# Register loads four at a time, one transfer per block of sorted rows, routing moved within the steps

## The edit

SyncE and TensorE take four numbers into registers with one instruction where each took them one at a time; TensorE takes those of the next group between the hidden layer and the transposes. A block comes with one transfer of 68 columns; before, its 64 channels came twice, side by side, and the transpose of 128 columns gave both copies. Now the transpose gives 64 partitions, and VectorE writes the low halves to the other 64 from there. In the attention's steps the first part of the routing stands one step earlier, where the logits are made; the place in the table is found earlier within its step. TensorE's transposes of the attended rows, gates and ranks stand in another order.

```diff
@@ SyncE
-        for e in range(E):
-            end = sp.value_load(total_i[0:1, e:e + 1], min_val=e * CAP, max_val=e * CAP + TOK)
-            sp.dma_start(x_d[bass.ds(end, BLK), :], pad[:, e, :]).then_inc(pads_stored, 16)
+        for e in range(0, E, 4):
+            _, ends = nc.values_load_multi_w_load_instructions(
+                total_i[0:1, e:e + 4], engines=[mybir.EngineType.SP], min_val=0, max_val=E * CAP - BLK,
...
+            for j in range(4):
+                sp.dma_start(x_d[bass.ds(ends[j], BLK), :], pad[:, e + j, :]).then_inc(pads_stored, 16)
...
+            _, starts_at = nc.values_load_multi_w_load_instructions(
+                first_i[0:1, g * GRP:(g + 1) * GRP], engines=[mybir.EngineType.SP], min_val=0,
...
             for j in range(GRP):
-                i = g * GRP + j
-                at_row = sp.value_load(first_i[0:1, i:i + 1], min_val=0, max_val=E * CAP + (SPARE - 1) * BLK)
-                rows = x_d[bass.ds(at_row, BLK), :]
-                sp.dma_start(xin[g % LOADS][:, j, C:C + XR], rows).then_inc(xb_loaded[g % LOADS], 16)
-                sp.dma_start(xin[g % LOADS][:, j, 0:C], rows[:, 0:C]).then_inc(xb_loaded[g % LOADS], 16)
+                sp.dma_start(xin[g % LOADS][:, j, :], x_d[bass.ds(starts_at[j], BLK), :]
+                             ).then_inc(xb_loaded[g % LOADS], 16)
@@ ScalarE, x_high
-            act.copy(xg[g % 2][:], ps[:, 0, :]).then_inc(xhi_sb, 1)
+            act.copy(xg[g % 2][0:C, :], ps[0:C, 0, :]).then_inc(xhi_sb, 1)
@@ TensorE, back, ranks and step
             if b >= 1:
-                pe.wait_ge(gate_sb, b - 1)
+                pe.wait_ge(h2_ready, b)
             if b >= 2:
-                pe.wait_ge(rank_sb, b - 2)
+                pe.wait_ge(rank_sb, b - 1)
...
-            pe.wait_ge(h2_ready, min(b + 3, NB))
             pe.wait_ge(gate_sb, b + 1)
...
                 values(b, par, 0)
                 scores(b, par, 2)
-            if tail:
-                back(b - 1)
+            if 0 <= b - 3 < NB:
+                ranks(b - 3)
             if here:
                 values(b, par, 1)
                 scores(b, par, 3)
+            if tail:
+                back(b - 1)
...
                 values(b, par, 2)
                 scores(b, par, 4)
+            if lag:
+                gates(b - 2)
+            if here:
                 values(b, par, 3)
                 scores(b, par, 5)
-            if 0 <= b - 3 < NB:
-                ranks(b - 3)
...
-            if lag:
-                gates(b - 2)
-            if here:
@@ TensorE, the groups
             for j in range(GRP):
-                last = nc.tensor.transpose(ps[:, 0, j * BLK:(j + 1) * BLK], xin[g % LOADS][:, j, 0:2 * C], ident[:])
+                last = nc.tensor.transpose(ps[0:C, 0, j * BLK:(j + 1) * BLK], xin[g % LOADS][:, j, 0:C], ident[:])
...
-        def expert_of(i):
-            return pe.value_load(expert_i[0:1, i:i + 1], min_val=0, max_val=E - 1)
+        def experts_of(g):
+            _, e = nc.values_load_multi_w_load_instructions(
+                expert_i[0:1, g * GRP:(g + 1) * GRP], engines=[mybir.EngineType.PE], min_val=0, max_val=E - 1,
...
-                e = expert_of(g * GRP + j)
+                e = chosen_by[g][j]
...
+        chosen_by = {0: experts_of(0)}
         for g in range(NG + 2):
             if g < NG:
                 hidden(g)
+            if g + 1 < NG:
+                chosen_by[g + 1] = experts_of(g + 1)
             if g + 1 < NG:
                 x_in(g + 1)
@@ VectorE, step
             if tail:
                 attended(b - 1)
...
             if late:
-                for part in range(0, 6):
-                    route(b - 3, part)
+                choose(b - 3)
+                place_rows(b - 3)
             if tail:
                 residual(b - 1)
-            if late:
-                for part in range(6, 11):
-                    route(b - 3, part)
-                choose(b - 3)
...
-            if late:
-                place_rows(b - 3)
+            if lag:
+                logits(b - 2)
+                for part in range(0, 3):
+                    route(b - 2, part)
             if b + 1 < NB:
                 query_lo(b + 1, 1 - par)
             if tail:
                 normed(b - 1)
-            if 0 <= b - 2 < NB:
-                logits(b - 2)
+            if lag:
+                for part in range(3, 11):
+                    route(b - 2, part)
@@ VectorE, x_low
-            low = xg[g % 2][C:128, :]
-            tt(low, ps[C:128, 0, :], low.bitcast(F32), ALU.subtract).then_inc(xlo_sb, 1)
+            tt(xg[g % 2][C:128, :], ps[0:C, 0, :], xg[g % 2][0:C, :].bitcast(F32), ALU.subtract).then_inc(xlo_sb, 1)
```

More of the change, by code:

```diff
@@ L181, in build @@
     place[0] = a_base
-    xin = [at(f"xin{k}", [BLK, GRP, C + XR]) for k in range(LOADS)]
+    xin = [at(f"xin{k}", [BLK, GRP, XR]) for k in range(LOADS)]
     xg = [at(f"xg{k}", [128, GRP * BLK], F32R) for k in range(2)]
@@ L310, in _ @@
         sp.wait_ge(total_ready, 1)
-        for e in range(E):
-            end = sp.value_load(total_i[0:1, e:e + 1], min_val=e * CAP, max_val=e * CAP + TOK)
-            sp.dma_start(x_d[bass.ds(end, BLK), :], pad[:, e, :]).then_inc(pads_stored, 16)
+        for e in range(0, E, 4):
+            _, ends = nc.values_load_multi_w_load_instructions(
+                total_i[0:1, e:e + 4], engines=[mybir.EngineType.SP], min_val=0, max_val=E * CAP - BLK,
+                skip_runtime_bounds_check_because="an expert has at most TOK rows of its CAP")
+            for j in range(4):
+                sp.dma_start(x_d[bass.ds(ends[j], BLK), :], pad[:, e + j, :]).then_inc(pads_stored, 16)
         sp.wait_ge(h2_stored, NB * 32)
@@ L323, in _ @@
                 sp.wait_ge(share_ready, g - LOADS + 1)
+            _, starts_at = nc.values_load_multi_w_load_instructions(
+                first_i[0:1, g * GRP:(g + 1) * GRP], engines=[mybir.EngineType.SP], min_val=0,
+                max_val=E * CAP + (SPARE - 1) * BLK, skip_runtime_bounds_check_because="the table's blocks lie in x_d")
             for j in range(GRP):
-                i = g * GRP + j
-                at_row = sp.value_load(first_i[0:1, i:i + 1], min_val=0, max_val=E * CAP + (SPARE - 1) * BLK)
-                rows = x_d[bass.ds(at_row, BLK), :]
-                sp.dma_start(xin[g % LOADS][:, j, C:C + XR], rows).then_inc(xb_loaded[g % LOADS], 16)
-                sp.dma_start(xin[g % LOADS][:, j, 0:C], rows[:, 0:C]).then_inc(xb_loaded[g % LOADS], 16)
+                sp.dma_start(xin[g % LOADS][:, j, :], x_d[bass.ds(starts_at[j], BLK), :]
+                             ).then_inc(xb_loaded[g % LOADS], 16)
         for k in range(STORES):
@@ L894, in x_in @@
         def x_in(g):
-            pe.wait_ge(xb_loaded[g % LOADS], (g // LOADS + 1) * GRP * 32)
+            pe.wait_ge(xb_loaded[g % LOADS], (g // LOADS + 1) * GRP * 16)
             if g:
@@ L898, in x_in @@
             for j in range(GRP):
-                last = nc.tensor.transpose(ps[:, 0, j * BLK:(j + 1) * BLK], xin[g % LOADS][:, j, 0:2 * C], ident[:])
+                last = nc.tensor.transpose(ps[0:C, 0, j * BLK:(j + 1) * BLK], xin[g % LOADS][:, j, 0:C], ident[:])
             last.then_inc(xg_ps, 1)
-        def expert_of(i):
-            return pe.value_load(expert_i[0:1, i:i + 1], min_val=0, max_val=E - 1)
+        def experts_of(g):
+            _, e = nc.values_load_multi_w_load_instructions(
+                expert_i[0:1, g * GRP:(g + 1) * GRP], engines=[mybir.EngineType.PE], min_val=0, max_val=E - 1,
+                skip_runtime_bounds_check_because="the table holds the numbers of experts")
+            return e
         def hidden(g):
@@ L1204, in step @@
         def step(b):
-            par, tail, late = b % 2, 0 <= b - 1 < NB, 0 <= b - 3 < NB
+            par, tail, lag, late = b % 2, 0 <= b - 1 < NB, 0 <= b - 2 < NB, 0 <= b - 3 < NB
             if tail:
                 attended(b - 1)
+            if b == 1:
+                var_a(2)
+                normed_a(2)
             if late:
-                for part in range(0, 6):
-                    route(b - 3, part)
+                choose(b - 3)
+                place_rows(b - 3)
             if tail:
                 residual(b - 1)
-            if late:
-                for part in range(6, 11):
-                    route(b - 3, part)
-                choose(b - 3)
             if b + 1 < NB:
                 key_lo(b + 1, 1 - par)
+            if b == 1:
+                var_a(NPAIR - 1)
             if tail:
                 variance(b - 1)
-            if late:
-                place_rows(b - 3)
+            if lag:
+                logits(b - 2)
+                for part in range(0, 3):
+                    route(b - 2, part)
             if b + 1 < NB:
@@ L1246, in _ @@
         pads()
[L1247 to L1251, removed]
+        for b in range(NB + 3):
             step(b)
@@ L1297, in shares @@
         def shares(g):
```

(4 more changed lines are left out.)

## The computation

```python
h = tok(x)                                   # softmax over 9 neighbours, tanh scores
n = layernorm(h); a = sigmoid((n @ q_weight) @ n.T)
h = h + a @ n
n = layernorm(h)
probs = softmax(n @ gate_w + gate_b)         # 16 experts, the best 2 kept and renormalised
out = h + sum_e share_e * ((silu(n @ w1[e]) * (n @ w2[e])) @ w3[e])
```

## The kernel as it stood

| | before |
|---|---|
| median of 3 runs | 580.26 us (579.85 to 581.83) |
| profiled execution | 580.29 us, span 578.5 us |
| mean granted clock of TensorE | 0.69 |
| PE busy | 381.4 us (66%) |
| PEld (weight loads) busy | 277.8 us (48%) |
| DVE (VectorE) busy | 252.6 us (44%) |
| POOL (GpSimd) busy | 270.8 us (47%) |
| ACT (ScalarE) busy | 165.0 us (29%) |
| SyncE's queue, from one block's transfers to the next, ahead of the first group | 1.57 us |
| idle of TensorE ahead of the blocks' matmuls, 374 to 540 us | 21.1 us, 17.1 us of it "issue" |

### One profiled run, no edit

How to read it: one execution, slowest core, us unless ns; L and a number is a source line. 1 busy time by engine, 2 the same in 40 slices (tenths; PEclk the granted TensorE clock), 3 DMA queues, 4 the chain that set the end, 5 groups by cost and what they waited for, 6 DMA issues and landing times.

```text
span 578.5 us, 7536 instructions
## 1 busy us (share of the span) xinstructions
PE 381.4 (66%) x1870; PEld 277.8 (48%) x1870; DVE 252.6 (44%) x726; ACT 165.0 (29%) x259; POOL 270.8 (47%) x263
## 2 busy tenths in 40 slices
PE   6766869859999999451000006897899889987800
PEld 5433557435666555341000004776677677776600
DVE  1869936634577777757000002333333333333205
ACT  0496644415554554100000002222222222222100
POOL 2000507451147777786777710255555555555540
PEclk9897965959999999855555555557655665567555
DMA  2490020201121221111341012222222222221028
GB/s 62 100 143 1 0 55 1 67 14 40 33 44 38 52 60 35 30 20 31 62 113 21 22 30 42 51 59 58 55 57 57 58 57 56 56 58 44 19 81 253
DMA packets 76955, 30.87 MB, mean 53 GB/s; under 512 B 68388, under 2 KB 72484, under 8 KB 76804
## 3 DMA queue, kind: packets, MB, share of 16 engines
q1 hardware_dynamic: 68784, 23.49, 19.1%
q0 software_dynamic: 7552, 6.84, 4.7%
q10 hardware_dynamic: 580, 0.07, 0.1%
HBM read 16.26 MB, written 10.96 MB: 47 GB/s over the span
## 4 chain that ended last, share of the span: by engine, by line
PE 47%; POOL 18%; issue 12%; DVE 9%; DMA 5%; SPq 4%; ACT 4%; POOLq 0%; DVEq 0%
POOL x_d L416 15%; PE ps L915 14%; PE ps L932 7%; PE ps L775 5%; PE ps L786 4%; PE ps L899 4%; PE ps L923 4%; PE ps L727 2%; DMA y<-y_d 2%; ACT th L472 2%; POOL y_d L430 2%; SPq L258 2%; PE ps L819 1%; SPq L260 1%; DMA xk<-in_x 1%
## 5 line engine op out<-in xcount | busy, mean ns | idle before, releaser
L430 POOL DMA_INDIRECT y_d<-yb,goes_to x108 | 103.4, 957 | 119.6 <-DVE yb L1317 94.3
L416 POOL DMA_INDIRECT x_d<-xrow,slot_i x112 | 119.8, 1069 | 36.3 <-issue 36.3
L1286 DVE TENSOR_TENSOR xg<-ps,xg 64x512 fp32r<-64x512 f32 x27 | 18.8, 695 | 178.4 <-ACT xg L606 178.4
L606 ACT CAST xg<-ps 128x512 fp32r<-128x512 f32 x27 | 15.8, 586 | 220.2 <-PE ps L899 220.2
L915 PE MATMUL ps<-w_hi,xg 128*128 x108 | 57.7, 534 | 28.7 <-issue 20.1
L899 PE MATMUL ps<-ident,xin 128*128 128x128 f32 x108 | 28.5, 420 | 71.4 <-DMA xin<-x_d 71.4
L542 ACT ACTIVATE att<-ps 108x744 f32<-108x744 f32 (+1 forms) x56 | 43.3, 789 | 66.9 <-PE ps L775 66.9
L899 PEld LDWEIGHTS ps<-ident,xin 128*128 128x128 f32 x108 | 21.6, 217 | 71.6 <-issue 71.6
L915 PEld LDWEIGHTS ps<-w_hi,xg 128*128 128x128 f32 x108 | 28.7, 265 | 55.3 <-issue 55.3
L786 PE MATMUL ps<-att,xs 108*64 108x372 f32 (+1 forms) x224 | 49.3, 529 | 8.4 <-DVE o_t L1120 8.2
L932 PE MATMUL ps<-w_s,prod_t 128*128 x216 | 52.6, 392 | 3.0 <-issue 2.0
(11 more groups left out here) (183 smaller groups left out, 617.5 us busy)
## 6 DMA issues: line engine op xcount, KB each, us to landing
xin<-x_d SPq DMA_DIRECT2D x108, 34.0 KB, 1.7
xin<-x_d SPq DMA_DIRECT2D x108, 32.0 KB, 1.8
xs<-xn_all SPq DMA_DIRECT2D x16, 189.0 KB
y<-y_d SPq DMA_DIRECT2D x6, 364.0 KB, 8.5
w_f<-in_L_ffn_w SPq DMA_DIRECT2D x4, 512.0 KB
x_d<-xrow,slot_i POOLq DMA_INDIRECT x112, 2.3
y_d<-yb,goes_to POOLq DMA_INDIRECT x108, 2.2
h<-h_d SPq DMA_DIRECT2D x1, 1484.0 KB, 8.5
```

What stands on the lines that cost most here:

```text
L416: nc.gpsimd.indirect_dma_start(x_d, bass.IndirectOffsetOnAxis(ap=slot_i[0:rows, b, k, t:t + 1], axis=0), xrow[0:rows, b, t, :], None).then ...
L430: nc.gpsimd.indirect_dma_start(y_d, bass.IndirectOffsetOnAxis(ap=goes_to[g % STORES][:, j:j + 1], axis=0), yb[g % STORES][:, j, :], None). ...
L1286: tt(low, ps[C:128, 0, :], low.bitcast(F32), ALU.subtract).then_inc(xlo_sb, 1)
```

## Measured

Run time went down by 11.7%.

The changed kernel takes 513.04 us (median of 4 runs, 512.29 to 513.36), before 580.25 us; the ratio is 0.8835, interval 0.8816 to 0.8855.

What follows compares the result with a forecast made beforehand. The prediction took TensorE to bound the 27 groups, with GpSimd next. It took 32 us off for the groups and about 3 us for the head, and forecast 543 us, range 519 to 566 us.

Steps and rivals of the forecast that it cites:

- the groups: The 27 groups behind the attention: TensorE's group falls from 7.2 to about 6.0 us, so 32 us go.
- the head: At the head of the groups' stage: four blocks at 1.57 us each become shorter, about 3 us more saved.
- the time of a block: TensorE's blocks in the groups: 0.74 us each at the low clock with one load per group, where now 0.88 us.
- the clock: TensorE in the groups: the present share of high clock stays, giving about 6.0 us a group.
- the attention: Routing beside the attention, up to the last scatter into x_d: only re-ordered, so nothing or a microsecond either way.
- The new wait of 0.5 us: TensorE in each group: one new wait of 0.5 us, counted in the 6.8 us a group at the low clock.
- GpSimd as the next bound: Scatters in the groups: if denser work holds the high clock, GpSimd bounds at about 5.1 us and 55 us go.
- SyncE's queue: Block transfers in the groups: the single transfer spares this queue, which doesn't bound the groups; no gain priced there.
- The way to the other side: TensorE ahead of the transposes: a load of four costs four loads, fully exposed; about 595 us, chance of slower 0.05.

## Looking back

### Why the prediction missed its range

It forecast 543 us, faster by 37 us; 67 us went. (Its terms, 32 us for the groups and 3 us for the head, add up to 35.) The direction and the place were right; the sizes of its terms were wrong (the time of a block, the clock, the head, the attention), and one bound was left out.

**The main cause.** In the groups TensorE stopped ahead of every block for instructions on registers: for each number a load, 0.36 us, and a check of its bounds, 0.28 us, eight of each in a group of four blocks. With them TensorE's group took 7.0 us; without them it is no longer than GpSimd's, 5.05 us. With TensorE's eight checked loads put back alone, the changed kernel took 571.6 us instead of 513.0 us. Taking out either part is nearly enough: eight loads without checks took 515.7 us, and one load of four numbers with its checks 516.7 us. So neither the batching nor the missing checks is the cause by itself. SyncE's part of the change was needed too: in the kernel before, one unchecked load of four on TensorE alone gave 562.4 us. What counted is that loads and checks together no longer keep TensorE's group above GpSimd's time; what is saved beyond that gained 2.7 to 3.6 us here. The prediction saw the stops, but looked neither at the checks nor at how long the instructions of a stop take. The profile doesn't count register instructions as busy, so loads and checks both show as idle with the cause "issue".

**The time of a block without its load.** This is the term that failed. The prediction put a block at 0.74 us at the low clock once the loads are gone, so 0.14 us saved of 0.88, and a group at 6.8 us. Behind the first of its group a block measured 0.43 us at the low clock and 0.24 us at the high one: the stop cost 0.45 to 0.64 us a block. The 0.74 is twice the distance of the two matmuls of a block, 0.37 us at the low clock before. That distance belongs to a block that doesn't stand right behind another one; before, stops parted them all. In the changed kernel the first block of a group still shows it, 0.38 us here, and in the next block, right behind, the two matmuls stand 0.21 us apart:
```profile
340.38 0.57 PE L920 MATMUL ps<-w_hi,xg 128*128 x1 [1.47 <-DVE xg L1293]
340.76 0.41 PE L920 MATMUL ps<-w_lo,xg 128*128 x1
340.97 0.41 PE L920 MATMUL ps<-w_hi,xg 128*128 x1
341.18 0.41 PE L920 MATMUL ps<-w_lo,xg 128*128 x1
```
The first matmul counts as busy for 0.57 us, one right behind another for 0.41 us. So part of what a stop costs shows as work: before, TensorE's idle ahead of the blocks was only 0.9 us a group (21.1 us in 374 to 540 us). The chapter "Wait — 56ns, not 53.3ns?" of the Trainium skill's page "TensorE: Matmul & The Clock Gate" gives a distance of N / 1.2 GHz for N columns on the cold array, an estimate of 0.213 us for these 256 columns; the trace's 0.21 us agrees. A whole group at the low clock then takes about 5.05 us, an estimate by the starts in timelines of the changed kernel: 0.77 for the transposes of xin, 0.85 for those of the product, 1.57 for the projection, and 0.57 + 3 x 0.43 for the hidden layer:
```profile
411.44 0.97 PE L901 MATMUL ps<-ident,xin 128*64 128x128 f32 x4 [1.74 <-DMA xin<-x_d]
...
412.21 1.06 PE L928 MATMUL ps<-ident,prod 128*128 128x128 f32 x4
...
413.06 1.81 PE L937 MATMUL ps<-w_s,prod_t 128*128 x8
...
414.63 0.53 PE L920 MATMUL ps<-w_hi,xg 128*128 x1
```
That is level with GpSimd's 5.05 us, not 1.75 us above it. The new wait of 0.5 us that the prediction added per group didn't show here either: TensorE waits for blocks ahead of the transposes, and the load of four numbers, 0.33 us in the trace's records, falls into that wait or beside matmuls still at work.

**The clock.** The prediction took a group as 6.0 us, which is what its two prices, 6.8 us at the low clock and 4.6 us at the high one, give at a granted clock of 0.68. That was the best of the windows of 22 us in that stage; the seven from 374 to 528 us had 0.50 to 0.68, 0.58 in the mean. After, the five from 356 to 466 us had 0.84 to 0.92, 0.88 in the mean. By the prediction's own prices, with GpSimd's 5.05 us for the high clock, that alone would make a group about 5.45 us, an estimate, and a gain of 47 us in the groups. The shorter block covers the rest, and by the sum above the clock then matters little; no run kept the low clock through the stage, so that is not shown.

**GpSimd as the next bound.** The prediction named it, with about 5.1 us a group and 55 us of gain as the best case, on the condition that denser work holds the high clock. The size came so: 5.05 us, and 52.1 us less between the first and the last scatter into y_d. The condition was not met as stated: the high clock prevailed, but TensorE was less busy than before (16.89 of 22 us in a window at 0.92).

**SyncE's queue.** The prediction said that it doesn't bound the groups. In the kernel before that held, with 6.3 us against TensorE's 7.0 us; it was the next bound in line and was left out of the sum, which went from TensorE straight to GpSimd. With TensorE's load batched and all else left as it was, the kernel took 562.4 us, 6.4 us a group, and TensorE waited for blocks. With only the checks gone, on both queues, it took 545.3 us. The change shortened SyncE's part as well, so this bound, to which the prediction gave no price, took nothing from the gain; that was luck.

**The head.** The prediction allowed 3 us for it. The way from the last scatter into x_d to the first into y_d got 10.8 us shorter. The first blocks' transposes came 3.9 us earlier after that scatter (345.7 - 333.9 = 11.8 us before, 337.9 - 330.0 = 7.9 us after), which is the part that was counted. The other 6.9 us is the fill: a product comes two groups after its hidden layer, so the first scatter stands behind the work of three groups, each of which got shorter. With TensorE's eight checked loads put back alone the distance was 362.5 - 330.3 = 32.2 us, between the 36.2 us before and the 25.4 us after: 6.8 us of it come from the loads and checks.

**The attention.** The prediction gave it nothing or a microsecond; the last scatter into x_d moved by 3.9 us. In the chain of the kernel before, the rest of the routing stood between the residual and the variance, on which GpSimd's next step depends:
```profile
208.82 0.62 DVE bn_c L1131
...
209.53 0.18 DVE r_m L1172
...
213.01 0.17 DVE so_far L1192
...
214.09 0.54 DVE bn_s L1136
...
214.91 1.51 POOL bn_s L396
```
The same stretch after the change has the choice ahead of the residual:
```profile
207.24 0.64 DVE bn_c L1139
...
210.23 0.54 DVE bn_s L1144
...
211.04 1.51 POOL bn_s L399
```
The chain went through VectorE's small operations, 209.53 to 213.18 us, and GpSimd's step started at 214.91 us before, at 211.04 us after; the prediction looked only at the number of scatters. With the order of the attention changed alone, the trace's last scatter stood at 329.8 us against 333.9 us. The traces of all kernels agree: 333.2 to 334.5 us with the old order, 328.2 to 330.3 us with the new one. Which part of the new order did it was not parted, and the runs with the order alone spread by 13.7 us, so its effect on the time is not shown by them.

**The way to the other side**, that a load of four costs as much as four loads and stands exposed, at 595 us: the load of four took 0.33 us in the trace's records, a load of one 0.30 us (medians). With the checks put back behind the batched load, up to 1.29 us did stand exposed ahead of the transposes, and the kernel took 516.7 us, because GpSimd's 5.05 us covered it.

### What to carry to other kernels

Where an engine idles by "issue" ahead of every block, look at the instructions between the blocks before pricing what the profile shows: here a checked load of a register cost 0.64 us, 0.36 of it the load and 0.28 the check. Estimate a freed block from back-to-back rows of the same shape, not from the distance inside a block that stands alone. And line up all bounds of a stage in order (here 7.0, 6.3 and 5.05 us a group): the gain ends at the first one that the change doesn't move.

### What the runs showed that I had not expected

The share of time in which TensorE is busy did not tell its clock. Before, it was busy 20.34 of 22 us in one window at a granted clock of 0.50, the lower level of 1.2 GHz throughout; after, 16.89 of 22 us at 0.92. With eight unchecked loads it was busy 20.04 us and had the high clock for most of the time, and with the checks behind the batched load 14.50 us with the high clock throughout (one window each of the kernel before and of these two):
```profile
418.00:440.00 22.00, 20.34 (x75) 16.78 (x75) 7.71 (x28) 5.29 (x10) 11.53 (x13) 0.50 0.25 57
```
```profile
374.00:396.00 22.00, 20.04 (x110) 16.26 (x108) 11.41 (x44) 7.52 (x15) 16.57 (x18) 0.88 0.22 55
```
```profile
374.00:396.00 22.00, 14.50 (x112) 12.99 (x112) 11.10 (x45) 6.62 (x14) 16.75 (x18) 1.00 0.24 57
```
Part of this lies in the reading: the same matmul, back to back, counts 0.41 us at the low clock and 0.28 us at the high one. The rest is left open. A check costs the same on both queues that were measured: 0.28 us a number on TensorE and 1.56 - 1.28 = 0.28 us on SyncE.
